# Two graph-attention layers on eight cores: rearranging the short steps between the layers

### Which function is being tuned?

```python
h = relu(layernorm(x))
x = x + L0(h, adj)                 # attention over 4096 nodes, then elu
h = relu(layernorm(x))
x = x + L1(h, adj, adj)
# in L1, for each of three heads:
hW = h @ W
hp = (node_adj > 0) @ hW           # neighbours' sums
e_plus = leaky_relu(concat([hp, hm]) @ a)
att = where(edge_adj > 0, e_plus[None, :], NEG_INF)
att = softmax(att, axis=1)
edge_support += att * edge_adj @ hW
# and
node_support = node_adj_norm @ h   # "support"
edge_output = gru(node_support, h); node_output = gru(edge_support / 3, h)
return de * edge_output + dn * node_output
```

### What was edited?

The exp table is asked for by a one-element activation ahead of the last `elu` steps. The denominators' two operations move from VectorE to GpSimd, with a semaphore between them. VectorE decodes the row exponents after `whole_part(1)`; `low_part(0)` comes after the decoding, and `whole_part(2)` moves into the loop over units, behind `weights(0)`. `weights(0)` on VectorE becomes four operations of one tile each, and ScalarE starts on each tile as it comes; the semaphore counts of later units shift by three.

```diff
@@ gpsimd
+            pool.wait_ge(g_ready, 1)
+            den = [xh[:, :, :, s, F].rearrange("p t h -> p h t") for s in range(2)]
+            pool.tensor_copy(den[0], g_all[:, :, :]).then_inc(den_high, 1)
+            pool.wait_ge(den_high, 1)
+            pool.tensor_tensor(den[1], g_all[:, :, :], den[0], ALU.subtract).then_inc(den_ready, 1)
 
             pool.wait_ge(t_ready, 1)
@@ scalar
+            act.activation(warm[:, 0:1], b76[:, 0:1], ACT.Exp)
             for b in range(BANKS):
                 elu(C1 - 1, b)
...
             def weights(n):
                 o, r = divmod(n, GU)
-                act.wait_ge(u16_done, n + 1)
                 for jt in range(act_tiles(n)):
                     row = unit_rows(n).start + jt
+                    if n == 0 or jt == 0:
+                        act.wait_ge(u16_done, n + Q if n else jt + 1)
@@ vector
             v.wait_ge(g_ready, 1)
-            den = [xh[:, :, :, s, F].rearrange("p t h -> p h t") for s in range(2)]
-            step(v.tensor_copy(den[0], g_all[:, :, :]))
-            v.tensor_tensor(den[1], g_all[:, :, :], den[0], ALU.subtract).then_inc(den_ready, 1)
...
+                if n == 0:
+                    for j in range(Q):
+                        v.tensor_tensor(uw[:, j, :], m16[:, j, :], nrow[:, 0, :], ALU.mult).then_inc(u16_done, 1)
+                    return
                 v.tensor_tensor(uw[:, unit_rows(n), :], m16[:, unit_rows(n), :],
                                 nrow[:, o, :].unsqueeze(1).to_broadcast([P, Q, CW]), ALU.mult).then_inc(u16_done, 1)
...
             def clamped(n):
-                v.wait_ge(u16_done, n + 1)
+                v.wait_ge(u16_done, n + Q)
...
             whole_part(0)
             whole_part(1)
-            low_part(0)
-            whole_part(2)
 
             v.wait_ge(exps_done, 1)
             step(v.tensor_scalar(rsi[:, :], bank[0][:, 0:P].bitcast(I32), 23, None, ALU.logical_shift_right))
             v.tensor_scalar(rt[:, :], rsi[:, :], -2048.0, 2048.0 * 255, ALU.mult, ALU.add).then_inc(rt_ready, 1)
+            low_part(0)
             v.wait_ge(rows_done, 1)
...
             for n in range(NU):
                 weights(n)
-                if 0 < n < NU - 2:
+                if n < NU - 2:
                     whole_part(n + 2)
```

More of the change, by code:

```diff
@@ L235, in graph_layers @@
         g_in, g_out, d_in, d_out = sem("e_g_in"), sem("e_g_out"), sem("e_d_in"), sem("e_d_out")
-        g_ready, den_ready = sem("e_g_ready"), sem("e_den_ready")
+        g_ready, den_high, den_ready = sem("e_g_ready"), sem("e_den_high"), sem("e_den_ready")
         exps_done, rt_ready, rows_done, nrow_act, nrow_dve = (sem("e_exps_done"), sem("e_rt_ready"), sem("e_rows_done"),
```

### What did one profiled run look like?

One profiled execution on the slowest core, in us unless ns is written; L12 is line 12 of the kernel. 1 busy time (PEld: TensorE's weight loads), 2 busy tenths in 40 slices (PEclk: granted clock), 3 DMA queues, 4 the chain that ended last, 5 costly groups with the idle time before them and its releaser, 6 DMA issues.

```text
span 399.8 us, 8628 instructions; the slowest of 8 cores (396.5 to 399.8 us)
## 1 busy us (share of the span) xinstructions
PE 370.3 (93%) x3649; PEld 337.0 (84%) x3649; DVE 309.2 (77%) x523; ACT 285.9 (71%) x376; POOL 42.5 (11%) x51
## 2 busy tenths in 40 slices
PE   4799999999999999999799999999896999988981
PEld 4798999999999999999799999997454678866840
DVE  1957776777998867899977899774827999899915
ACT  1487767666788976887786878973613899898941
POOL 1510100101101010104002000005000000050000
PEclk9999999999999999999999999999989899998998
DMA  6899999999999999999999992052988000000000
GB/s 118 198 67 84 104 132 82 83 85 84 86 85 108 79 116 105 81 85 100 97 113 111 79 94 25 2 107 65 348 161 213 3 0 3 0 2 2 2 2 26
DMA packets 24630, 33.35 MB, mean 83 GB/s; under 512 B 3952, under 2 KB 13712, under 8 KB 24592
## 3 DMA queue, kind: packets, MB, share of 16 engines
q0 software_dynamic: 12864, 20.97, 58.5%
q1 hardware_dynamic: 11728, 11.83, 12.5%
HBM read 76.29 MB, written 2.38 MB: 197 GB/s over the span
## 4 chain that ended last, share of the span: by engine, by line
PE 77%; DVE 10%; ACT 5%; issue 4%; DMA 2%; SPq 1%; DVEq 0%
PE banks L1048 56%; PE banks L1166 5%; PE banks L1081 3%; ACT mask L560 2%; PE banks L968 2%; DMA xs<-in_x 2%; DVE w L777 2%; PE banks L1029 2%; DVE mask L869 1%; PE banks L1068 1%; PE banks L975 1%; PE banks L958 1%; DVE full L863 1%; PE banks L1016 1%; ACT mask L553 1%
## 5 line engine op out<-in xcount | busy, mean ns | idle before, releaser
L1048 PE MATMUL banks<-hx,w 128*128 128x129 f32 x2048 | 231.2, 275 | 2.6 <-DVE w L777 2.4
L1048 PEld LDWEIGHTS banks<-hx,w 128*128 128x128 f32 x2048 | 229.6, 192 | 3.1 <-DVE w L777 2.7
L777 DVE SCALAR_TENSOR_TENSOR w<-rel,scal,mask 128x1024 f32<-128x1024 f32 x127 | 166.7, 1318 | 38.0 <-PE banks L1048 34.6
L515 ACT ACTIVATE rel<-rrow,scal 128x1024 f32<-128x1024 f32 x96 | 117.4, 1235 | 31.1 <-DVE w L777 31.0
L560 ACT ACTIVATE mask<-mask,kb 128x512 int16<-128x512 bf16 x84 | 53.8, 709 | 3.4 <-DVE mask L879 3.3
L1166 PEld LDWEIGHTS banks<-mask 128*128 128x128 bf16 x768 | 46.9, 100 | 10.3 <-issue 5.2
L1166 PE MATMUL banks<-mask 128*128 128x129 f16 x768 | 50.9, 224 | 3.9 <-ACT mask L560 3.6
L515 ACT ACTIVATE rel<-banks,scal 128x1024 f32<-128x1024 f32 x31 | 37.2, 1203 | 14.7 <-DVE w L777 14.7
L365 POOL DMA_DIRECT2D mask<-in_adj_b x32 | 23.0, 725 | 161.6 <-DMA mask<-in_adj_b 143.6
L879 DVE TENSOR_TENSOR mask<-m,est 128x2048 bf16<-128x2048 bf16 x24 | 30.3, 1262 | 0.0
L869 DVE TENSOR_TENSOR mask<-full,mask 128x512 f16<-128x512 f32 x24 | 17.7, 736 | 3.7 <-ACT mask L553 3.5
(11 more groups left out here) (211 smaller groups left out, 273.3 us busy)
## 6 DMA issues: line engine op xcount, KB each, us to landing
mask<-in_adj_b POOLq DMA_DIRECT2D x32, 512.0 KB, 55.5
m<-mask POOLq DMA_DIRECT2D x4, 1024.0 KB, 10.1
xs<-in_x SPq DMA_DIRECT2D x8, 256.0 KB, 7.9
xg<-in_x SPq DMA_DIRECT2D x4, 512.0 KB, 12.9
mask<-h_d SPq DMA_DIRECT2D x4, 512.0 KB, 8.1
rrow<-r_d SPq DMA_DIRECT2D x3, 512.0 KB, 11.8
h_d<-h SPq DMA_DIRECT2D x3, 512.0 KB, 11.2
h_d<-rel SPq DMA_DIRECT2D x1, 512.0 KB, 6.5
```

The costliest lines, as they stand in the source:

```text
L515: act.activation(rel[:, k % 2, :], rrow[:, c % 2, :] if c else wide, ACT.Relu, bias=nes[:, j:j + 1], scale=es2[:, j:j + 1]).then_inc(rel_d ...
L777: v.scalar_tensor_tensor(w[:, k % SLW, :], rel[:, k % 2, :], es[:, j:j + 1], mask[:, c, j, :], ALU.add, ALU.mult).then_inc(w_done, 1)
L1048: last = pe.matmul(acc[c % 2][it // PER][:, at:at + F1], w[:, k % SLW, it * P:(it + 1) * P], hx[:, j, 0:F1], start=j == 0 and it % PER == ...
```

### What were the times without the change?

| what | value |
|---|---|
| time, three runs | 400.29, 401.88, 424.68 us |
| time of the profiled execution | 402.04 us |
| span of the profiled execution, slowest core | 399.8 us |
| TensorE busy | 370.3 us (93%) |
| VectorE busy | 309.2 us (77%) |
| ScalarE busy | 285.9 us (71%) |
| GpSimd busy | 42.5 us (11%) |
| `whole_part`, L863, 24 of them | mean 736 ns |
| `low_part`, L869, 24 of them | mean 736 ns |
| `weights` on VectorE, L879, 24 of them | mean 1262 ns |
| `weights` on ScalarE, L560, 84 tiles | mean 709 ns |
| `attend`, L1166, 768 matmuls | mean 224 ns |

### What happened to the run time?

New time over old: 0.9915, so faster.

The changed kernel takes 398.76 us against 402.79 us before, both medians over all runs taken (7 each). Two runs of each kernel were disturbed as the one of 424.68 us was; over the other five, with medians of 401.88 and 398.61 us, the ratio is put at 0.9915, with a 95% interval of 0.9888 to 0.9942, that is some 3.4 us less. The profiled execution took 398.77 us.

The account below looks back on a forecast made before the run. Bound: a chain of small steps between the layers, VectorE its longest link. Terms of 0.8 and 2.4 us make 3.2 at the first weighted sum, 2.5 lasting: from about 401.2 to 398.8 us, range 396.8 to 401.2.

Parts of the forecast that it names:

- The table: Between the layers, loading the exp table before layer 0's last products end saves VectorE's 0.8 us wait, not the 1.28 us load.
- The decoding: Between the layers, VectorE starts decoding the row exponents 2.4 us earlier, at about 306.7 us, just when TensorE has them.
- The step that failed: Ahead of the first weighted sum, the support's products stay 3.25 us on TensorE, so tile by tile gives TensorE nothing.
- The lead of 0.9 us for ScalarE from the tile by tile form: At the first unit, taking the first mask product tile by tile lets ScalarE start about 0.9 us earlier.
- The forecast's counter-case: Second layer: VectorE's rhythm, GpSimd's strided copies or the delayed second mask product lose the lead within a few units; 401.8 us.
- That not all of it lasts: From 343 us the chain runs through ScalarE and VectorE; of 3.2 us, 2.1 to 3.2 remain at the end, likeliest 2.5.
- The rival that GpSimd's strided copies slow VectorE: In the second layer, GpSimd's strided copies slow VectorE beside them; one of several ways to lose the lead, giving 401.8 us.

### Why was the prediction right, and where it was off?

398.8 us was forecast and 398.76 measured, at a ratio of 0.9915 (0.9888 to 0.9942) to the kernel before. That the two agree to a tenth is luck. The forecast took 2.5 us (2.1 to 3.2) off a start of about 401.2 us, which gives 398.7; the gain was 3.4 us, above that range, and the undisturbed runs of the kernel before have a median of 401.88 us. The gain was put 0.9 us too low and the start 0.7 us too low.

The main cause of the gain is that VectorE now decodes the row exponents as soon as TensorE has their sums. With the denominators and the old order put back and all else as changed, the kernel took 401.13 us instead of 398.76, and 2.7 us more passed between layer 0's last product and the end (median of the eight cores). Three of these cores lost 1.7 us in the score sums, the products ahead of the copies, where the granted clock fell; on the other five it was 2.5 us more, and 1.9 us more on the two whose clock stayed full. The same stretch fell by 3.4 us in the whole change, from 120.16 to 116.76.

Step by step, the stretch from layer 0's last product to the end of the last weighted sum, in us, each line adding one thing to the line above (medians of the cores that lost nothing in the score sums; for the third line one core, whose clock stayed full throughout). What a step is worth depends on the order in which they are added:

| kernel | stretch | step |
|---|---|---|
| before | 105.45 | |
| TensorE's idle time filled, clock kept up | 104.88 | -0.57 |
| table early and first unit by tiles, on a core whose clock stays up | 103.61 | -1.27 |
| denominators to GpSimd | 102.79 | -0.82 |
| new order: the changed kernel | 101.74 | -1.05 |

*The table, forecast 0.8 us.* The stretch up to the copies of the score sums fell by 0.93 us. With only the early exp taken out again, the end came 0.88 us later. As forecast, the gain is VectorE's wait and not the 1.28 us of the load. The Trainium skill, "ScalarE: Activation LUTs", section "What ACT_TABLE_LOAD costs", gives about 1283 ns for a load and about 1380 ns for a drain beside it. The first number agrees with the 1.28 us of the trace; of the second nothing is seen here, as the load ends at 278.92 us and the exp starts at 278.93 in the kernel before, and the measurement decides.

*The decoding, forecast 2.4 us earlier.* It is 2.38 us earlier, measured from the start of the exponents' sums, and on seven of the eight cores it starts 0.05 us behind their end. This was right. Apart from the clock it is worth 1.9 us at the end of the attention, the last two steps of the table. The order gave 1.5 us at the decoding and 1.0 to 1.1 at the end, the denominators about 0.8 at both.

*The step that failed: that the support's products, 3.25 us on TensorE, stay as they are ahead of the first weighted sum, and that the tile by tile form therefore gives TensorE nothing.* The products took 3.3 us before (median of the cores) because TensorE's granted clock fell to 0.50 there on seven of the eight cores, behind idle times of 1.7 to 2.5 us; in the changed kernel TensorE is idle for only 0.56 us on the slowest core and 0.12 us on the others, the clock stays at 1.00 and they take 1.89 us. With ten useless products put into the idle time of the kernel before, the eight took 1.89 us there too. The price in the forecast was thus a price of the old idle time, which the change itself took away. The first weighted sum started 4.64 us earlier and not 3.2. Of the 1.4 us in between, the clock alone brings 0.6: with the useless products, the first weighted sum came 3.29 us behind the row spreading and not 3.86, and then waited 0.71 us for ScalarE's clamps. The tile by tile form, which starts ScalarE earlier, brings the other 0.8: in the changed kernel it came 2.50 us behind the row spreading, and 3.30 us with the first unit in one piece. At the end of the attention the clock is worth 0.57 us beside the late decoding of the kernel before, and 0.6 to 0.9 us once table and tiles are there. The Trainium skill, "TensorE: Matmul & The Clock Gate", section "What's actually happening", says that the clock is gated by the engine's recent activity, 1.2 GHz after idleness and 2.4 GHz under sustained work; the trace and the run with the useless products agree.

*The lead of 0.9 us for ScalarE from the tile by tile form.* ScalarE's first clamp did start 0.8 us earlier for it. But ScalarE then waited 1.21 us for VectorE's second mask product, which stands behind four single products (1.43 us instead of 1.22) and behind the third feature product. With the first unit in one piece that wait is 0.21 us and the last weighted sum ends 0.14 us earlier. The lead was worth nothing at the end. The forecast's counter-case had named one part of this, that the third product delays the second unit's mask product, and priced it at the whole lead; with the old order alone put back the wait was 0.73 us and the stretch behind the first weighted sum 0.5 us shorter.

*That not all of it lasts, forecast 2.1 to 3.2 us at the end.* A part was lost, but more was left than forecast: of 4.64 us at the first weighted sum 3.7 are left at the last one and 3.4 at the end. I had read the loss from the late part of the chain; it comes right at the start, as ScalarE's work fills the chain from the second unit on, 30 us earlier than before. The last 0.4 us are lost in the tail. On the slowest cores 0.3 of it stands in the final four transposes, which follow a wait of 4.42 us: they took 0.66 us at a granted clock of 1.00 in the profile before and 0.96 us at 0.61 in the profile after. Why the clock is up there on some cores and not on others was not tried; the kernels of this study had tails from 14.53 to 15.00 us.

*The rival that GpSimd's strided copies slow VectorE.* They cost VectorE under 0.1 us: its first two feature products take 1.36 us beside GpSimd's cast and 1.29 us on the slowest core, where they start only after that cast. Putting the denominators back on VectorE lost 0.8 us.

### What carries over to other kernels?

A duration read from a trace holds for the clock it ran at: before TensorE's time behind a wait is put into a sum, look at the granted clock there, and ask whether the change shortens the wait that lowered it. In a chain of short steps, put first what another engine waits for, and move what has slack to the engine that idles; but follow the displaced work to its new place, since here a third of the order's gain was lost when it came to stand ahead of the next unit's operation. Where differences are below half a per cent, stretches measured from a common event on every core decide what the kernel's time cannot.

### What did the hardware show beyond that?

- GpSimd's cast of 128x96 elements into a strided place took 0.61 us on the core where VectorE was idle (core 2 of the changed kernel) and 1.14 to 1.15 us on the seven where VectorE's products ran beside it, while the two operations of VectorE took 1.36 us in place of 1.29. The Trainium skill, "GPSIMD Engine Reference", section "1. Specifications", says that the two share their interfaces to SBUF; these numbers agree, and show which of the two paid here.
- Whether TensorE's clock falls is not settled by the length of its idle time alone. With table and tiles alone and the late decoding, it stayed full behind a wait of 2.50 us on one core, and fell behind 2.48 to 2.50 us on three others that lost nothing elsewhere either and that ended 0.6 to 0.9 us later. In the kernel before it fell behind 1.67 us on one core (with another 0.83 us idle shortly ahead, within the exponents' sums) and stayed full behind 2.07 us on another. With the old order alone put back it stayed full behind 0.5 to 1.8 us on all eight. What else decides it was not tried.
- A fall of the clock during the score sums (granted clock 0.76 over the 7 us around them) cost a core 1.7 us, on one core of eight in the kernel before as in the changed one, and on three with only table and tiles.
